# Forward tile transform on two 64-column tiles, with four transpose banks and 128-partition spectra copies

## The edit

A turn now takes eight tile pairs: two fills are transposed, on four PSUM banks (`ps[0..3]`) and four SBUF buffers in place of two, and then the two fills of the turn before are transformed. Each 100 x 128 block is multiplied in four matmuls, with 64 columns of it as weights (one half of the image, `h`) and 50 columns of the transform moved (real or imaginary, `v`); real parts go to output partitions 0 to 63 and imaginary parts to 64 to 127, which is how `spec` lies. The copies into `spec` cover all 128 partitions: VectorE makes one copy of an even turn and one of an odd turn's second half, ScalarE one of the odd turn's first half. The statistics use banks 2 and 3; the variance is read ahead of the second group, and TensorE waits for it there.

```diff
-        px = [xp[:, 4 * W * r:4 * W * r + 4 * W] for r in (2, 3)]
+        px = [xp[:, 4 * W * r:4 * W * r + 4 * W] for r in range(4)]
...
# VectorE, spectra
-                    for h in ((1,) if n % 2 else (0, 1)):
-                        src = pw[n % 2][C * h:C * h + C, :, 0:4 * PX].rearrange("p b (t v f) -> p v f b t", v=2, f=SLOTS)
-                        for v in range(2):
-                            dst = spec[C * v:C * v + C, :, 64 * h + 8 * n:64 * h + 8 * n + 8].rearrange("p f (b t) -> p f b t", b=2)
-                            ins = dve.tensor_copy(dst, src[:, v])
+                    h = n % 2
+                    src = pw[n % 2][:, h:2, 0:8 * SLOTS].rearrange("p h (t f) -> p h f t", f=SLOTS)
+                    dst = spec.rearrange("p f (h t) -> p h f t", h=2)[:, h:2, :, 8 * n:8 * n + 8]
+                    ins = dve.tensor_copy(dst, src)
                     ins.then_inc(fw_odd_upper if n % 2 else fw_even, 1)
-                    if more and grp and n == 0:
-                        variance(it, u + 1, 0)
...
                     spread(it, u + 1, 0)
+                    variance(it, u + 1, 0)
                 spectra(it, u, 1, more)
...
# ScalarE, pixels_and_spectra
+                def odd_spectra(m):
+                    k = grp * FW_FILLS + m
+                    act.wait_ge(px_used, upto(it, u, T1_ALL, 2 * (k + 1)))
...
+                    src = pw[1][:, 0, 0:8 * SLOTS].rearrange("p (t f) -> p f t", f=SLOTS)
+                    act.copy(spec[:, :, 8 * m:8 * m + 8], src).then_inc(fw_odd_lower, 1)
...
+                    act.copy(px[n % 4][0:PX, :], ps[n % 4][0:PX, :]).then_inc(t1_done, 1)
+                    if n >= 5 and n % 4 == 1:
+                        odd_spectra((n - 3) // 2)
+                odd_spectra(FW_FILLS - 1)
...
# TensorE, pixels_and_spectra
+                for d in range(FW_FILLS + 1):
+                    if more and grp and d == 1:
+                        mean(it, u + 1, 0, 1)
+                        pe.wait_ge(v_ready, upto(it, u + 1, 2, 1))
+                    if d < FW_FILLS:
+                        for n in (2 * d, 2 * d + 1):
...
+                                ins = pe.transpose(ps[n % 4][0:PX, P * j:P * j + P], tile, ident[:, :])
+                            ins.then_inc(t1_full, 1)
+                    if d >= 1:
+                        m = d - 1
...
-                        for j in range(4):
-                            ins = pe.matmul(pw[(m // 2) % 2][:, m % 2, PX * j:PX * j + PX],
-                                            px[m % 2][0:PX, P * j:P * j + P], fwd[0:PX, :], start=True, stop=True)
-                        ins.then_inc(px_used, 1)
+                        for n in (2 * m, 2 * m + 1):
+                            pe.wait_ge(t1_done, upto(it, u, T1_ALL, grp * T1_FILLS + n + 1))
+                            for j in range(4):
+                                t = SLOTS * (4 * (n % 2) + j)
+                                for h in range(2):
+                                    for v in range(2):
+                                        ins = pe.matmul(pw[m % 2][C * v:C * v + C, h, t:t + SLOTS],
+                                                        px[n % 4][0:PX, P * j + C * h:P * j + C * h + C],
+                                                        fwd[0:PX, SLOTS * v:SLOTS * v + SLOTS], start=True, stop=True)
+                            ins.then_inc(px_used, 1)
```

More of the change, by code:

```diff
@@ L196, in conv_preact_kernel @@
         y_t = xp[:, 0:12 * W].rearrange("p (q n) -> p q n", q=4)
-        z_t = px[1][:, 0:4 * C]
+        z_t = px[3][:, 0:4 * C]
         xh += [u2[:, 4 * W * r:4 * W * r + 4 * W].rearrange("p (c v w) -> p c v w", v=2, w=W) for r in range(8)]
@@ L507, in spread @@
                 dve.wait_ge(stat_mean, upto(it, u, 4, 2 * n + 1))
-                dve.tensor_copy(m[:, 9:10], ps[1][:, 0:1])
-                link(dve.tensor_tensor(m[:, 2:3], m[:, 0:1], ps[1][:, 0:1], ALU.subtract))
+                dve.tensor_copy(m[:, 9:10], ps[3][:, 0:1])
+                link(dve.tensor_tensor(m[:, 2:3], m[:, 0:1], ps[3][:, 0:1], ALU.subtract))
                 dve.scalar_tensor_tensor(m[:, 3:4], m[:, 2:3], m[:, 2:3], m[:, 1:2],
@@ L514, in variance @@
                 dve.wait_ge(stat_mean, upto(it, u, 4, 2 * n + 2))
-                dve.tensor_scalar(sm[n][:, 4:5], ps[0][:, 0:1], EPS, None, ALU.add).then_inc(v_ready, 1)
+                dve.tensor_scalar(sm[n][:, 4:5], ps[2][:, 0:1], EPS, None, ALU.add).then_inc(v_ready, 1)
             def scale(it, u, n):
@@ L761, in pixels_and_spectra @@
             def pixels_and_spectra(it, u, grp, more):
-                for n in range(T1_FILLS + 1):
+                def odd_spectra(m):
+                    k = grp * FW_FILLS + m
+                    act.wait_ge(px_used, upto(it, u, T1_ALL, 2 * (k + 1)))
+                    if m == 1 and grp > 0:
+                        act.wait_ge(fq_full, upto(it, u, FQ_ALL, grp * FQ_FILLS))
+                    src = pw[1][:, 0, 0:8 * SLOTS].rearrange("p (t f) -> p f t", f=SLOTS)
+                    act.copy(spec[:, :, 8 * m:8 * m + 8], src).then_inc(fw_odd_lower, 1)
@@ L763, in pixels_and_spectra @@
+                for n in range(T1_FILLS):
                     if more and grp and n == 5:
                         root(it, u + 1, 0)
[L765 to L786, removed]
+                    k = grp * T1_FILLS + n
@@ L788, in products @@
+                    act.wait_ge(t1_full, upto(it, u, T1_ALL, k + 1))
+                    if k >= 4:
+                        act.wait_ge(px_used, upto(it, u, T1_ALL, k - 3))
+                    act.copy(px[n % 4][0:PX, :], ps[n % 4][0:PX, :]).then_inc(t1_done, 1)
+                    if n >= 5 and n % 4 == 1:
+                        odd_spectra((n - 3) // 2)
+                odd_spectra(FW_FILLS - 1)
             def products(it, u, grp):
@@ L861, in mean @@
                 pe.wait_ge(stat_ready, upto(it, u, 4, 2 * n + j + 1))
-                pe.matmul(ps[1 - j][:, 0:1], gmean[:, :], sm[n][:, 0:1] if j == 0 else sm[n][:, 3:4],
+                pe.matmul(ps[3 - j][:, 0:1], gmean[:, :], sm[n][:, 0:1] if j == 0 else sm[n][:, 3:4],
                           start=True, stop=True).then_inc(stat_mean, 1)
@@ L1011, in pixels_and_spectra @@
             def pixels_and_spectra(it, u, grp, more):
-                for n in range(T1_FILLS + 1):
-                    if more and grp and n == 2:
+                for d in range(FW_FILLS + 1):
+                    if more and grp and d == 1:
                         mean(it, u + 1, 0, 1)
-                    if n < T1_FILLS:
-                        k = grp * T1_FILLS + n
-                        if k >= 2:
-                            pe.wait_ge(t1_done, upto(it, u, T1_ALL, k - 1))
-                        pe.wait_ge(tb_ready, upto(it, u, TB_ALL, k // 2 + 1))
-                        for j in range(4):
[L1022 to L1028, removed]
+                        pe.wait_ge(v_ready, upto(it, u + 1, 2, 1))
+                    if d < FW_FILLS:
+                        for n in (2 * d, 2 * d + 1):
+                            k = grp * T1_FILLS + n
+                            if k >= 4:
+                                pe.wait_ge(t1_done, upto(it, u, T1_ALL, k - 3))
+                            pe.wait_ge(tb_ready, upto(it, u, TB_ALL, k // 2 + 1))
+                            for j in range(4):
+                                tile = tb[d % 2][:, PX * (4 * (n % 2) + j):PX * (4 * (n % 2) + j) + PX]
+                                ins = pe.transpose(ps[n % 4][0:PX, P * j:P * j + P], tile, ident[:, :])
+                            ins.then_inc(t1_full, 1)
+                    if d >= 1:
+                        m = d - 1
+                        k = grp * FW_FILLS + m
+                        if k >= 2:
                             for done in ((fw_odd_upper, fw_odd_lower) if k % 2 else (fw_even,)):
@@ L1033, in pixels_and_spectra @@
                             pe.wait_ge(fq_done, upto(it, u, FQ_ALL, FQ_FILLS))
-                        pe.wait_ge(t1_done, upto(it, u, T1_ALL, grp * T1_FILLS + m + 1))
-                        for j in range(4):
-                            ins = pe.matmul(pw[(m // 2) % 2][:, m % 2, PX * j:PX * j + PX],
-                                            px[m % 2][0:PX, P * j:P * j + P], fwd[0:PX, :], start=True, stop=True)
-                        ins.then_inc(px_used, 1)
+                        for n in (2 * m, 2 * m + 1):
+                            pe.wait_ge(t1_done, upto(it, u, T1_ALL, grp * T1_FILLS + n + 1))
+                            for j in range(4):
+                                t = SLOTS * (4 * (n % 2) + j)
[5 more added lines that the diff above has]
+                            ins.then_inc(px_used, 1)
             def products(it, u, grp, more, inverses=False):
```

## The computation

```python
x = x + _L0_conv_ref(_gn(x), L0_conv_conv_w, L0_conv_conv_b, L0_conv_bias)
x = x + _L1_conv_ref(_gn(x), L1_conv_weight_re, L1_conv_weight_im)

# in _L1_conv_ref, M_TILE = 8, N = 10
tiles = xp[:, :, r_idx[:, None, :, None], c_idx[None, :, None, :]]
Xre, Xim = _t2d(tiles, None, FWD_MATS, 1.0)
Yre = einsum('blixy,oixy->bloxy', Xre, weight_re) - einsum('blixy,oixy->bloxy', Xim, weight_im)
Yim = einsum('blixy,oixy->bloxy', Xre, weight_im) + einsum('blixy,oixy->bloxy', Xim, weight_re)
ore, _ = _t2d(Yre, Yim, INV_MATS, 1.0 / N)
```

## Where the time went without the edit

| what | value |
|---|---|
| median of 3 runs | 2595.34 us (2573.27 to 2605.55) |
| profiled execution | 2592.12 us, span 2590.3 us |
| TensorE (PE) busy | 2425.9 us, 94% |
| TensorE weight loads (PEld) busy | 1972.0 us, 76% |
| VectorE (DVE) busy | 1790.0 us, 69% |
| ScalarE (ACT) busy | 1262.3 us, 49% |
| granted TensorE clock, mean | 0.963 of full |

### One profiled run, no edit

One profiled execution on the slowest core, in us unless ns is written; L12 is line 12 of the kernel. 1 busy time (PEld: TensorE's weight loads), 2 busy tenths in 40 slices (PEclk: granted clock), 3 DMA queues, 4 the chain that ended last, 5 costly groups with the idle time before them and its releaser, 6 DMA issues.

```text
span 2590.3 us, 65600 instructions
## 1 busy us (share of the span) xinstructions
PE 2425.9 (94%) x27876; PEld 1972.0 (76%) x27876; DVE 1790.0 (69%) x3219; ACT 1262.3 (49%) x2194; POOL 706.8 (27%) x952
## 2 busy tenths in 40 slices
PE   1899999999999999999999999999999999999987
PEld 1497786968869597795978869698795978869686
DVE  2386776867767676676867857677776867758655
ACT  1255463644635455354644636456363644636444
POOL 3515132041511315122141411415132141320410
PEclk8899999999999999999999999999999999999989
DMA  9606336071451805427062450805427063360402
GB/s 261 190 2 178 85 94 168 14 213 37 115 147 41 222 2 149 113 63 200 14 196 54 115 148 28 225 11 154 108 71 192 14 180 70 103 160 14 119 1 66
DMA packets 221702, 280.79 MB, mean 108 GB/s; under 512 B 15588, under 2 KB 212708, under 8 KB 212964
## 3 DMA queue, kind: packets, MB, share of 16 engines
q1 hardware_dynamic: 219680, 275.05, 39.3%
q10 hardware_dynamic: 1732, 1.54, 0.2%
HBM read 209.42 MB, written 67.11 MB: 107 GB/s over the span
## 4 chain that ended last, share of the span: by engine, by line
PE 78%; DVE 13%; ACT 3%; issue 3%; SPq 2%; DMA 0%; DVEq 0%; ACTq 0%
PE pw L1036 15%; PE pw L1055 14%; PE ps L962 9%; PE ps L1023 7%; PE ps L1107 7%; DVE u L631 6%; PE ps L968 5%; PE ps L1080 4%; DVE s_x L619 4%; PE ps L978 3%; PE pw L881 3%; PE pw L946 2%; PE pw L918 2%; PE pw L902 2%; PE pw L912 1%
## 5 line engine op out<-in xcount | busy, mean ns | idle before, releaser
L1036 PE MATMUL pw<-fwd,xp 100*128 100x100 f32 x4096 | 556.8, 283 | 11.0 <-DVE s_x L619 5.7
L419 POOL TENSOR_TENSOR pairs<-s_x 128x504 f32<-128x504 f32 (+1 forms) x272 | 279.4, 1027 | 1049.1 <-DMA s_x<-in_x_dram 836.5
L1036 PEld LDWEIGHTS pw<-fwd,xp 100*128 100x128 f32 x4096 | 522.3, 200 | 22.8 <-DVE s_x L619 10.0
L619 DVE COPY s_x<-pw 64x400 f32<-64x400 f32 x768 | 439.6, 572 | 136.1 <-PE pw L1036 127.2
L771 ACT COPY xp<-ps 100x512 f32<-100x512 f32 x512 | 297.8, 585 | 295.9 <-PE ps L1023 294.9
L1055 PE MATMUL pw<-wf,s_x 128*128 128x128 f32 x3200 | 395.1, 279 | 8.6 <-issue 8.6
L1055 PEld LDWEIGHTS pw<-wf,s_x 128*128 128x128 f32 x3200 | 371.2, 192 | 12.0 <-issue 11.2
L799 ACT COPY u<-pw 128x512 f32<-128x512 f32 (+1 forms) x416 | 235.2, 569 | 281.3 <-PE pw L1055 281.3
L567 DVE TENSOR_TENSOR xr<-ps,xr 128x512 f32<-128x512 f32 x256 | 172.0, 682 | 269.2 <-PE ps L978 269.2
L631 DVE TENSOR_TENSOR u<-ps,u 100x512 f16<-100x512 f32 x512 | 313.3, 682 | 47.4 <-ACT u L810 44.5
L1023 PE MATMUL ps<-ident,s_x 128*100 128x128 f32 x2048 | 329.5, 290 | 11.7 <-DVE s_x L600 11.7
(11 more groups left out here) (82 smaller groups left out, 2495.1 us busy)
## 6 DMA issues: line engine op xcount, KB each, us to landing
xr<-in_x_dram SPq DMA_DIRECT2D x64, 1024.0 KB, 16.2
out_dram<-xr SPq DMA_DIRECT2D x64, 1024.0 KB, 10.2
s_x<-in_x_dram SPq DMA_DIRECT2D x496, 128.0 KB, 3.0
xp<-in_x_dram SPq DMA_DIRECT2D x128, 256.0 KB, 5.2
u<-in_x_dram SPq DMA_DIRECT2D x128, 256.0 KB, 5.2
wf<-in_p_w_dram SPq DMA_DIRECT2D x1, 3200.0 KB, 12.4
xr<-in_q_w_dram SPq DMA_DIRECT2D x1, 3200.0 KB, 19.5
s_x<-in_x_dram SPq DMA_DIRECT2D x16, 96.0 KB, 2.5
```

The source lines that it names most:

```text
L419: pool.tensor_tensor(two[:, :, 1:W - 1], dst[:, :, 0:W - 2], dst[:, :, 2:W], ALU.add).then_inc(pool_step, 1)
L619: ins = dve.tensor_copy(dst, src[:, v])
L1036: ins = pe.matmul(pw[(m // 2) % 2][:, m % 2, PX * j:PX * j + PX], px[m % 2][0:PX, P * j:P * j + P], fwd[0:PX, :], start=True, stop=True)
```

## Timing with the edit

The edit cost 1.3% of the run time.

The changed kernel takes 2626.53 us (median of 4 runs, 2615.63 to 2629.26) against 2597.7 us (2573.27 to 2605.55) for the kernel before, run beside it: ratio 1.0127, interval 1.0092 to 1.0161. It is slower, by a little over one per cent. Its profiled execution took 2629.26 us, with a span of 2627.4 us and a mean granted clock of 0.969.

What follows compares the result with a forecast made beforehand. TensorE was taken to bound the stage: 78 us more for the transform plus 8 for the variance wait, less 18 for copies and some 11 of old waits, gave about 57 us more: 2650 us, 8 in 10 between 2560 and 2800.

Steps and rivals of the forecast that it cites:

- slower by over 2 per cent: Whole kernel: the outcome class given a chance of 0.49, against 0.36 for within 2% and 0.15 for faster by over 2%.
- TensorE sets the time of this stage: Transpose and transform stage: TensorE sets the time, so VectorE's 439.6 us of spectra copies are mostly hidden.
- What the shorter copies save: Ends of the stage, before the products: one copy of 0.57 us less saves at most 32 x 0.57, about 18 us.
- old waits: Old stage: it waited on copies for only 11.0 us; some 11 us were taken off the sum.
- The loads set the pace of the transform: Old transform: a pair with a 128-column float load takes 115 ns even with 32 columns moved, so moving half doesn't help.
- two column tiles load together: New transform: condition for breaking even; at 27 ns a pair the transform costs 442 us, the kernel about 2570 us.
- Loads one after the other: New transform: if the two tiles' loads don't overlap, at half of 109 ns a pair, the kernel takes some 3040 us.
- The price of the pairs: Transform on TensorE: 16,384 pairs at 32 ns, 524 us, against 4,096 at 109 ns, 446 us: 78 us more.
- The wait for the variance: TensorE's new wait: perhaps half a microsecond in each of 15 images, 8 us.

## Review

### Why the prediction was right

The prediction was a small loss, 2650 us, with slower by over 2 per cent as the likeliest class; the kernel measured 2626.53 us, slower, but by 1.27 per cent: 29 us in place of 57. The main cause is that the two column tiles cost more on TensorE than the shorter copies save. With everything of the change kept but the transform put back on the whole array the kernel took 2549.35 us, 1.3 per cent faster than before; with the column tiles it is 1.3 per cent slower. The tile pairs of an image go in two groups of 64; the second one, which runs at full clock in all kernels, takes 24.47 us with the tiles and 22.14 us without them, and for 32 groups that is about 75 us. The shorter copies give back about 36 us.

- **TensorE sets the time of this stage: right.** VectorE's copies fell from 439.6 to 200.4 us, and with the 128-partition copies alone put into the kernel before it took 2549.47 us, 1.4 per cent less, some 36 us for 239 us of VectorE's work.
- **What the shorter copies save: right in place, a little too small.** The prediction gave 18 us at the ends of the groups and 11 us of old waits. In the run with the copies alone the stretches from the end of an image's two groups to the products, the matmuls that need a group's spectra whole, shrank by 0.70 and 0.61 us, which is 21 us in 16 images, and each second group became 0.71 us shorter, 11 us in 16 images.
- **The loads set the pace of the transform, and two column tiles load together: the second is right, the first not contradicted.** Before, a pair with 128 columns loaded took 109 ns. After, the records show a pair for either tile, about 7 ns apart, every 58.5 ns, so 29.2 ns a pair; a quarter of 109 is 27.2. Loads one after the other, at half of 109 ns a pair, would have given about 3040 us. The Trainium skill, page "TensorEngine Tiling (Array Packing)", section "Key Properties", says that different tiles can load and multiply in parallel; the trace agrees, with those 7 ns. That it is the load and not the moved columns that sets the pace rests on a row of the kernel before alone, 115 ns for a pair with 128 columns loaded and 32 moved; the change halves both.
- **The price of the pairs: mis-sized.** The prediction took 32 ns from the fp16 transposes on 64-column tiles, so 78 us. At 29.2 ns they cost 16,384 x 29.2 - 4,096 x 109, about 32 us.
- **The step that was missing: going from the whole array to the column tiles and back.** The transposes use the whole array, and between them and the tiled transform TensorE doesn't load weights ahead: the loads stand still for 0.18 us, and there and back costs 0.27 us. With seven such changes in a group, 7 x 32 x 0.27 is about 60 us. Two runs show it. With the same instructions in longer turns, four changes in a group, the second groups fell from 24.47 to 23.64 us, 0.28 us for each change less. With the tiles put into the kernel before, fifteen changes in a group, a fill (four tile pairs) took 1.64 us in place of 1.31. The Trainium skill, page "TensorEngine Tiling (Array Packing)", section "Key Properties", says that changing the tiling mode drains TensorE; the trace agrees, and 0.27 us for two changes is this case's price.
- **The wait for the variance: right in kind, too large.** It was taken as 8 us; the trace after puts 3.8 us on it, in 15 images.
- **The longer turns and the clock: in no term.** Span times mean granted clock (a share of full speed) estimates the time at full speed: 2494 us before, 2454 us with the copies alone, 2473 us with the turns and banks as well, and 2546 us with the tiles on top. So the turns and banks cost about 19 us, the wait for the variance among them. The clock gave time back: 0.969 to 0.973 in the four runs of the change, 0.963 to 0.970 in 13 of the kernel before.

So at full speed the loss is 52 us, close to the 57 us predicted, by terms that made up for each other, and that was luck: the pairs 78 us predicted and about 32 measured, the changes of form 0 and about 60, the longer turns with their wait 8 and about 19, the copies 29 and 36 to 40 saved. That 29 us were measured and not 52 fits the clock, which is no term of the prediction: at 0.963 before and 0.969 after, the profiled executions lie 37 us apart in span and 52 us at full speed. Why the clock was higher is not shown.

The pairs and the changes of form add up to some 92 us, more than the 75 us that whole groups show. Of the half microsecond a group between them 0.24 us is a wait: in 15 of the 16 second groups of the kernel with the transform on the whole array one run of transposes starts that much late, 0.15 us after a gather on VectorE ends, and with the tiles none does. The rest was not taken apart.

### What to carry to other kernels

Count the changes between whole-array and tiled matmuls, and not only the pairs: short runs that alternate pay each time, as the loads can't run ahead, so put the work of one form together as far as the buffers allow. A split like this one, four matmuls of 64 columns loaded and 50 moved for one of 128 and 100, gained nothing on TensorE (29.2 ns a pair against a quarter of 109); it has to earn its price where its output goes. Copies that are hidden behind a busy engine are worth only the waits at the starts and ends of a stage, here 36 us of 239. Compare granted clocks before comparing times: here spans 37 us apart are some 52 us apart at one clock.

### What was not expected of the hardware

With the column tiles in the kernel before, alternating after each fill, TensorE's clock stayed at the lower level for a whole group in 7 of the 16 images of the profiled execution, although the engine was recorded as busy for 45.88 of 46 us there. In each of those images the clock had fallen by the start of the group, and it rose again only after its end, 48 to 51 us after the start, about where the first products begin (at 48.6 to 48.9 us), which use the whole array; in the other images the same instructions ran at the higher level. In the changed kernel, with half as many changes, no image had more than 9.4 us of a first group at half speed. Why a busy stage kept the lower clock stays open; here it cost 121 us, nearly as much as the changes of form and the pairs together (130 us, from the second groups).
